# Graph layers on one core: edge steps as pairs of an edge tile and a block of 126 nodes, with block sums carried on VectorE

## The chip, the cores and the metric

One core of a Trainium2 chip runs the whole program in one launch. The metric is the device time of a run in microseconds (us). Engines are named as in the profile: PE is TensorE's matmul, PEld its weight load, DVE is VectorE, ACT is ScalarE, POOL is GpSimd, SP is SyncE, which here only issues DMAs.

## The reference

There are 12500 nodes with 128 features and 200000 edges, each with a source and a destination; the edges come sorted by destination. Two layers follow each other, each with a residual and a layer norm:

```python
# layer 0, a convolution: per edge a message of 8*32 values, summed by destination
xs1, xv1 = (x * a) @ w1            # per node; f0 in the kernel
w = silu(edge8 @ Wfc1) @ Wfc2      # per edge, 4*32 weights
m = products of w, xs1/xv1[src] and edge4     # 256 values per edge
mid = segment_sum(m, dst); x = layernorm(x + (mid * b) @ w2)
# layer 1, attention over edges and a self loop per node, 8 heads of 16
score = (q[src] * k[dst]) per head; alpha = softmax of score by dst
x1 = layernorm(x + segment_sum(v[src] * alpha, dst) @ Wo + bo)
x = layernorm(x + layernorm(x1 + gelu(x1 @ Wf1 + bf1) @ Wf2 + bf2))
```

The destinations (and so the number of edges of a node) are only known at run time.

## The kernel before

All values are 4-byte floats. The program is seven stages with a barrier between them, each with its own instruction stream per engine, joined by semaphores; the order within each engine is written out by hand.

**prepare** (L92 on) reads the destinations as 1568 tiles of 128 edges. In each tile the edges of one destination are a run. From comparisons of neighbours it derives a rank for each edge within its tile (`g.rel`), the rank of each tile's first run (`g.rank0`), where runs break (`g.reset`) and whether a tile's first run continues the one of the tile before (`g.keep`). 98 gathers on POOL (L285) fetch, for each node, the tile in which its run ends, from which the index tables `sum_idx`, `k_idx` and `chain_idx` are computed. Beside it PE and ACT compute `f0` for 98 blocks of 128 nodes (L405, L435).

**edge_convolution** walks 392 groups of 4 tiles; a half is 4 groups, 16 tiles. POOL issues one gather per tile, 128 rows of `f0` by source (L565), into four buffers. PE computes the edge weights from `attr` (L673, L682), ACT applies Silu (L577). DVE builds a one-hot of the rank for each tile (L633) and the messages (L638 to L658); PE multiplies one-hot and messages (L693), which gives the sum of each run; ACT copies PSUM into `out`, two buffers (L586), and SP stores 128 rows per tile to `sums0` (L522). SP also loads, once per half, the attributes and the source indices in one DMA each (L514, L516), two halves ahead.

**chain_sums** joins the runs that cross tile borders: first rows of all tiles are turned (PE, ACT), summed with a scan along the tiles (DVE, L821) and scattered to the node's row (POOL, L842). It runs once after each edge stage.

**finish_convolution** walks 14 chunks of 7 blocks of 128 nodes. POOL gathers the sums of each node by `sum_idx` (L989); PE, ACT and DVE apply the second weights, the norm and the q, v, k weights; POOL scatters the keys by run order to `k_runs` (L1010), so that the keys of a tile's runs lie in consecutive rows.

**edge_attention** has the same groups and halves. POOL gathers rows of q and v by source (L1259). SP loads per half the source indices (L1224), the reset rows (L1226) and, for each of the 16 tiles, reads the tile's first run number into a register (L1231, eight to a call) and copies 128 key rows from there (L1234); two halves are buffered. SP waits with `hold` (L66) until the half that used the buffers is done: its gathers, its scores (`e_diff`) and its key products. PE spreads the keys with the turned one-hot, DVE forms scores and maxima, ACT the exponentials, PE sums 144 values per run (L1438), ACT copies (L1289) and stores them from its own queue (L1296).

**finish_attention** is like the first one: 14 chunks, gathers of each node's sums on POOL (L1596) ahead of the roots of three norms (L1577 to L1582, also POOL), the joins and norms on DVE, the matrices of the feed-forward part on PE, Gelu, Identity and Exp on ACT.

## Time and profile before

| | us |
|---|---|
| median of 3 runs (5200.63 to 5212.82) | 5212.02 |
| span of the profiled execution, first to last instruction | 5215.3 |
| POOL busy | 3810.0 (73%) |
| PE busy | 3424.4 (66%) |
| DVE busy | 3225.9 (62%) |
| ACT busy | 1536.8 (29%) |

The profiled execution is one of its own, whose time is known only as its span; nothing of weight lies around that. Register, branch, semaphore and DMA-issuing instructions are not counted as busy, so SP has no line in this table: what it does is seen only in its queue's timeline and its waits. Spans of POOL are rough. DVE's and ACT's neighbouring instructions overlap by up to 0.1 us, so their busy times add up to a little more than the clock shows.

### The profile page before, as it was taken

What the parts mean: (1) busy time and instruction counts of PE and PEld (TensorE: products, weight loads), DVE (VectorE), ACT (ScalarE), POOL (GpSimd) and SP (SyncE); (2) the same over time, 40 slices, a digit from 0 to 9 for tenths busy, and PEclk for the clock granted to TensorE, in tenths of its full rate; (3) what the DMA queues carried; (4) which work ended last, traced back from release to release, by engine and by line L of the source; (5) the groups of instructions that cost most, each with busy time, mean ns of one, the idle gap of its engine ahead of it and who ended that gap; (6) DMA issues with size and microseconds to landing.
All of it is one profiled execution on the core that took longest, in us unless ns stands there. A gap on an engine that the chain in (4) does not pass through costs nothing. (4 is left out here: it accounts for less than half of the span.)

```text
span 5215.3 us, 84853 instructions
## 1 busy us (share of the span) xinstructions
PE 3424.4 (66%) x16820; PEld 2720.2 (52%) x16820; DVE 3225.9 (62%) x9695; ACT 1536.8 (29%) x3485; POOL 3810.0 (73%) x3859
## 2 busy tenths in 40 slices
PE   4477777777777777746556666665565665553876
PEld 3255555555555555534445555665555565552654
DVE  3466777777777777735445665665665665653775
ACT  2122222222222222223322222222222222222655
POOL 5677777777777777747767777777777777763775
PEclk7688989889888889868777787778888778886998
DMA  6366655555555555545457777777777777773221
GB/s 200 105 194 194 180 160 164 166 161 165 162 165 165 161 163 163 163 133 164 149 155 223 218 221 221 218 221 224 218 224 222 215 222 224 219 195 87 61 63 34
DMA packets 978461, 907.84 MB, mean 174 GB/s; under 512 B 132720, under 2 KB 891600, under 8 KB 978272
## 3 DMA queue, kind: packets, MB, share of 16 engines
q1 hardware_dynamic: 630752, 447.55, 27.9%
q0 software_dynamic: 140672, 343.98, 24.9%
q10 hardware_dynamic: 206976, 115.63, 7.3%
q8 instruction: 22, 0.36, 0.0%
q14 instruction: 39, 0.32, 0.0%
HBM read 516.99 MB, written 389.75 MB: 174 GB/s over the span
## 5 line engine op out<-in xcount | busy, mean ns | idle before, releaser
L565 POOL DMA_INDIRECT c_x<-table_f,c_idx x1568 | 1584.4, 1010 | 496.3 <-issue 438.6
L1259 POOL DMA_INDIRECT e_qv<-table_qv,e_idx x1568 | 1539.6, 982 | 490.3 <-issue 466.3
L693 PE MATMUL c_ps_s<-c_msg,c_hot 128*128 128x256 f32 x3136 | 928.7, 448 | 504.8 <-issue 420.7
L693 PEld LDWEIGHTS c_ps_s<-c_msg,c_hot 128*128 128x128 f32 x3136 | 654.3, 219 | 743.2 <-issue 639.3
L586 ACT ACTIVATE c_out<-c_ps_s 128x512 f32<-128x512 f32 x784 | 425.5, 595 | 1288.2 <-PE c_ps_s L693 1288.2
L1353 DVE TENSOR_TENSOR e_prod<-e_ps_k,e_qv 128x512 f32<-128x512 f32 x392 | 269.5, 687 | 631.9 <-DMA e_qv<-table_qv,e_idx 605.7
L1438 PE MATMUL e_ps_o<-e_rhs,e_hot 128*128 128x144 f32 x3136 | 504.7, 308 | 131.6 <-DVE e_rhs L1342 128.7
L1438 PEld LDWEIGHTS e_ps_o<-e_rhs,e_hot 128*128 128x128 f32 x3136 | 445.7, 206 | 170.4 <-issue 85.5
L1420 PE MATMUL e_ps_k<-e_keys,e_hot_t 128*128 128x128 f32 x3136 | 510.1, 316 | 7.7 <-DMA e_keys<-table_k_runs 6.3
L638 DVE TENSOR_TENSOR c_vy<-c_x,y 128x384 f32<-128x384 f32 x392 | 219.1, 559 | 477.2 <-DMA c_x<-table_f,c_idx 476.7
L1420 PEld LDWEIGHTS e_ps_k<-e_keys,e_hot_t 128*128 128x128 f32 x3136 | 480.4, 234 | 8.3 <-issue 6.7
L1289 ACT ACTIVATE e_out<-e_ps_o 128x288 f32<-128x288 f32 x784 | 279.0, 408 | 640.8 <-PE e_ps_o L1438 465.4
L682 PE MATMUL c_ps_w<-w_mix,c_hid 128*128 128x256 f32 x1568 | 461.6, 422 | 0.9 <-ACT c_hid L577 0.9
L1456 PE MATMUL e_ps_s<-ident,e_score 128*128 128x128 f32 x98 | 46.4, 473 | 604.1 <-DVE e_score L1358 604.1
L633 DVE TENSOR_SCALAR c_hot<-column,rel 128x128 f32<-128x128 f32 x1568 | 361.8, 311 | 127.2 <-DVE c_msg L658 120.3
L682 PEld LDWEIGHTS c_ps_w<-w_mix,c_hid 128*128 128x128 f32 x1568 | 344.1, 220 | 65.0 <-ACT c_hid L577 2.4
L1332 DVE TENSOR_SCALAR e_hot<-column,rel 128x128 f32<-128x128 f32 x1568 | 352.7, 305 | 23.1 <-PEq L86 16.8
L1409 PE MATMUL e_ps_t<-ident,e_hot 128*128 128x128 f32 x1568 | 307.3, 330 | 66.7 <-DVE e_hot L1332 66.7
L1342 DVE TENSOR_TENSOR e_rhs<-e_qv,e_rhs 128x512 f32<-128x512 f32 x392 | 252.4, 685 | 153.4 <-ACT e_rhs L1279 153.4
L1456 PEld LDWEIGHTS e_ps_s<-ident,e_score 128*128 128x128 f32 x98 | 17.9, 182 | 625.0 <-DVE e_score L1358 333.6
L673 PE MATMUL c_ps_h<-c_attr,w_hidden 16*128 16x256 f32 x784 | 282.1, 439 | 7.7 <-DMA c_attr<-in_edge_t 7.7
L1409 PEld LDWEIGHTS e_ps_t<-ident,e_hot 128*128 128x128 f32 x1568 | 224.4, 169 | 108.8 <-DVE e_hot L1332 94.9
(240 smaller groups left out, 4988.0 us busy)
## 6 DMA issues: line engine op xcount, KB each, us to landing
table_sums<-c_out SPq DMA_DIRECT2D x392, 512.0 KB
table_sums<-e_out ACTq DMA_DIRECT2D x392, 288.0 KB
e_keys<-table_k_runs SPq DMA_DIRECT2D x1568, 64.0 KB
c_x<-table_f,c_idx POOLq DMA_INDIRECT x1568
e_qv<-table_qv,e_idx POOLq DMA_INDIRECT x1568
c_attr<-in_edge_t SPq DMA_DIRECT2D x98, 128.0 KB
table_chains<-none SPq DMA_DIRECT2D x49, 256.0 KB
table_resets<-reset SPq DMA_DIRECT2D x8, 1568.0 KB
```

The costliest lines, as they stand in the source:

```text
L565: gp.indirect_dma_start(x_src[:, u % 4, k, :], None, g.f0, bass.IndirectOffsetOnAxis(ap=idx[:, h, c:c + 1], axis=0)).then_inc(gathered[u % ...
L586: last = nc.scalar.activation(out[:, u % 2, 2 * m:2 * m + 2, :], ps_s[u % 2][m][:, :].rearrange("p (k w) -> p k w", k=2), ACT.Copy)
L633: last = v.tensor_scalar(hot[:, b, k, :], g.column[:, :], g.rel[:, bass.ds(j * QT + k, 1)], None, ALU.is_equal)
L673: nc.tensor.matmul(ps_h[u % 2][:, 0:2 * P], g.w_hidden[q:q + 16, :], attr[q:q + 16, u // 4, :], start=True, stop=True).then_inc(hidden, 1)
L682: last = nc.tensor.matmul(ps_w[u % 2][:, 2 * pair:2 * pair + 2, :], hid[:, u % 2, P * pair:P * pair + P], g.w_mix[:, :, :], start=True, st ...
L693: last = nc.tensor.matmul(ps_s[u % 2][k // 2][:, W0 * (k % 2):W0 * (k % 2) + W0], hot[:, u % 2, k, :], msg[:, u % 2, k, :], start=True, st ...
L1259: gp.indirect_dma_start(qv[:, h, c, :], None, g.qv, bass.IndirectOffsetOnAxis(ap=idx[:, h, c:c + 1], axis=0)).then_inc(gathered[h][q], 16)
L1289: last = nc.scalar.activation(out[:, u % 2, 2 * m:2 * m + 2, :], ps_o[m][:, 0:2 * W1].rearrange("p (k w) -> p k w", k=2), ACT.Copy)
L1332: last = v.tensor_scalar(hot[:, h, QT * q + k, :], g.column[:, :], g.rel[:, bass.ds(j * QT + k, 1)], None, ALU.is_equal)
L1409: last = nc.tensor.transpose(ps_t[u % 2][:, k, :], hot[:, h, QT * q + k, :], g.ident[:, :])
L1420: last = nc.tensor.matmul(ps_k[u % 2][:, k, :], hot_t[:, u % 2, k, :], keys[:, h, QT * q + k, :], start=True, stop=True)
L1438: last = nc.tensor.matmul(ps_o[k // 2][:, W1 * (k % 2):W1 * (k % 2) + W1], hot[:, h, QT * q + k, :], rhs[:, h, QT * q + k, :], start=True, ...
```

## The change

An edge step is now a pair of an edge tile and a block of 126 nodes that it touches: S = 1664 steps (104 halves of 16, 416 groups) instead of 1568 tiles. A tile that touches two blocks is run twice. Within a step the one-hot goes by the node's place in its block (rows 1 to 126; in the attention row 0 stands for the tile's first destination where it continues from the tile before), no longer by rank. Steps of one block follow each other, and DVE adds to each step's sums those of the step before if it is the same block (`g.same_block`, `add_group` and `add`); so the last step of a block holds the sums of its nodes in order, and finishing stages read them with plain copies.

- prepare: works on steps; 13 gathers fetch rows of 770 words per tile (sources, destinations, attributes of 4, neighbours) from `tiles`; PE turns them; SP stores tables of steps. The 98 gathers and the three index tables go.
- edge_convolution: the one-hot is made on ACT (four Abs with a bias from `neg_rel`, one Relu); ACT's copies out of PSUM go; DVE gets four scalar_tensor_tensor per group, each after the one before. SP fetches the half's tile numbers, reads 16 of them into registers and copies 8 attribute rows per step. `chains0` and its clearing go, and the first chain stage with it.
- finish_convolution and finish_attention: 25 chunks of 4 blocks of 126 nodes. Sums are copied by SP, a row number per block read into a register; keys are stored by SP in node order; POOL's gathers and scatters go. In finish_attention two small DVE operations mark empty nodes, the Gelu runs in 4 steps of 512 columns per chunk instead of 8 of 448.
- edge_attention: SP reads two numbers per step and issues two copies per step, 126 rows of keys and one row; the numbers come by a DMA per half (`fetch`). The one-hot is one instruction per group; ACT's copies go; DVE gets four additions per group.
- chain_sums runs once, for the attention, over 13 columns of 128 steps.

```diff
-NB = -(-N_NODES // P)
-NP = NB * P
 HALF = 16
-T = -(-N_EDGES // (P * HALF)) * HALF
-assert T // (4 * 8) * 2 == NB
-EP = T * P
-NH = T // HALF
-TP, TC = 112, T // 112
-LEAD = 2 * P
+TILES = -(-N_EDGES // P)
+BLK = 126
+NB = -(-N_NODES // BLK)
+NP = NB * BLK
+S = -(-(TILES + NB - 1) // P) * P
+SC = S // P
+NH = S // HALF
+NF = -(-N_NODES // P)
+CHF = 7
+NCHF = NF // CHF
+assert S % 32 == 0 and NF == CHF * NCHF and S // 32 * 2 >= NB
 MUL, HID, HEADS, HD, FF = 32, 64, 8, 16, 512
 W0 = 8 * MUL
 W1 = C + 2 * HEADS
-AUX = P + 1
-CH = 7
+ROW = 2 * P + 4 * P + 2
+CH = 4
 NCH = NB // CH
+FAR = 1.0e6
 BIG = 1.0e30
 EPS = 1e-5
...
+            gp.wait_ge(tidx_ok, 1)
+            for c in range(SC):
+                gp.indirect_dma_start(tl[:, c, :], None, a["tiles"],
+                                      bass.IndirectOffsetOnAxis(ap=tidx[:, c:c + 1], axis=0)
+                                      ).then_inc(tiles_in, 16)
...
+            def fetch(i, h):
+                sp.dma_start(tile_of[:, h, :], g.rows[0:1, bass.ds((i * 2 + h) * HALF, HALF)]
+                             ).then_inc(tile_in[h], 16)
+
+            def load(i, h, more=True):
 
                 if not (isinstance(i, int) and i == 0):
                     hold(sp, hidden, i * U + 4 * h - 4, passed)
                     for q in range(4):
                         hold(sp, gathered[q], 16 * QT * (2 * i + h - 1), passed)
-                sp.dma_start(attr[:, h, :], a["edge8_t"][bass.ds(i * 2 + h, 1), :, :].rearrange("o p n -> p (o n)")
-                             ).then_inc(attr_in[h], 16)
-                sp.dma_start(idx[:, h, :], a["src_t"][bass.ds(i * 2 + h, 1), :, :].rearrange("o p n -> p (o n)")
-                             ).then_inc(idx_in[h], 16)
+                sp.dma_start(idx[:, h, :], g.src[:, bass.ds((i * 2 + h) * HALF, HALF)]).then_inc(idx_in[h], 16)
+                hold(sp, tile_in[h], 16 * (i + 1), passed)
+                for k0 in range(0, HALF, 8):
+                    _, nos = nc.values_load_multi_w_load_instructions(
+                        tile_of[0:1, h, k0:k0 + 8], engines=(mybir.EngineType.SP,), min_val=0, max_val=TILES - 1)
+                    for k, no in enumerate(nos, k0):
+                        row = 32 * (k // QT) + 8 * (k % 2)
+                        col = P * (k % QT // 2)
+                        sp.dma_start(attr[row:row + 8, h, col:col + P],
+                                     a["attr"][bass.ds(no, 1), :, :].rearrange("o f e -> (o f) e")
+                                     ).then_inc(attr_in[h][k // QT], 16)
+                if more:
+                    fetch(i + 1, h)
 
             def store(i, u):
                 j = i * U + u
-                hold(sp, staged, j + 1, passed)
+                hold(sp, added, QT * (j + 1), passed)
                 sp.dma_start(table[:, bass.ds(j * QT, QT), :], out[:, u % 2, :, :]).then_inc(stored[u % 2], 16)
 
-            def clear(i):
-
-                sp.dma_start(g.chains0[bass.ds(i * 2 * P, 2 * P), :].rearrange("(h p) w -> p h w", p=P),
-                             g.none0[:, :].unsqueeze(1).broadcast_to([P, 2, W0])).then_inc(cleared, 16)
-
+            def step(i, u, more=True):
+                if not early(i, u, 2):
+                    store(*back(i, u, 2))
+                if u % 4 == 3 and not late(i, u, U):
+                    load(i + 1, u // 4, more)
+
+            fetch(0, 0)
+            fetch(0, 1)
             load(0, 0)
...
+            def one_hot(i, u):
+
+                j, b = i * U + u, u % 2
+                for k in range(QT):
+                    last = nc.scalar.activation(apart[:, b, k, :], g.column[:, :], ACT.Abs,
+                                                bias=g.neg_rel[:, bass.ds(j * QT + k, 1)])
+                last.then_inc(apart_ok, 1)
                 if not early(i, u, 2):
-                    act.wait_ge(stored[u % 2], 16 * (4 * i + (u - 2) // 2 + 1))
-                for m in range(2):
-                    last = nc.scalar.activation(out[:, u % 2, 2 * m:2 * m + 2, :],
-                                                ps_s[u % 2][m][:, :].rearrange("p (k w) -> p k w", k=2), ACT.Copy)
...
+            def add_group(i, u, k):
+
+                j, b = i * U + u, u % 2
+                if k == 0 and not early(i, u, 2):
+                    v.wait_ge(stored[b], 16 * (4 * i + (u - 2) // 2 + 1))
+                if not (early(i, u, 1) and k == 0):
+                    v.wait_ge(added, j * QT + k)
+                before = out[:, b, k - 1, :] if k else out[:, 1 - b, QT - 1, :]
+                v.scalar_tensor_tensor(out[:, b, k, :], before, g.same_block[:, bass.ds(j * QT + k, 1)],
+                                       ps_s[b][k // 2][:, W0 * (k % 2):W0 * (k % 2) + W0], ALU.mult,
+                                       ALU.add).then_inc(added, 1)
+
+            v.memset(out[:, 1, QT - 1, :], 0.0).then_inc(zeroed, 1)
+            v.wait_ge(zeroed, 1)
             groups(v, step)
+            for u in range(U - 2, U):
+                v.wait_ge(summed, NG - U + u + 1)
...
-def chain_sums(nc, g, rows, table, width, name, heads, own):
...
+                    until(sp, mid_turned, 2 * (c - 1), passed)
+                    _, lasts = nc.values_load_multi_w_load_instructions(
+                        g.own_row[0:1, bass.ds(c * CH, CH)], engines=(mybir.EngineType.SP,), min_val=0, max_val=S)
+                    for k, row in enumerate(lasts):
+                        sp.dma_start(own[:, b, k, :], g.sums0[bass.ds(row * P, P), :]).then_inc(own_ok[b], 16)
...
+                    sp.dma_start(rows(g.k, c), keys[NODES, b, :, :]).then_inc(keys_out[b], 16)
...
+            def load(i, u, more=True):
 
                 h = u // 4
                 if not early(i, u, U):
                         hold(sp, gathered[h][q], 16 * QT * i, passed)
                     hold(sp, diff_ok, 2 * i + h - 1, passed)
                     hold(sp, keyed, i * U + u - 4, passed)
-                sp.dma_start(idx[:, h, :], a["src_t"][bass.ds(i * 2 + h, 1), :, :].rearrange("o p n -> p (o n)")
-                             ).then_inc(idx_in[h], 16)
+                sp.dma_start(idx[:, h, :], g.src[:, bass.ds((i * 2 + h) * HALF, HALF)]).then_inc(idx_in[h], 16)
                 sp.dma_start(reset[:, h, :, :],
                              g.resets[bass.ds((i * 2 + h) * HALF, HALF), :, :, :].rearrange("t h m e -> (t h) m e")
                              ).then_inc(reset_in[h], 16)
+                hold(sp, rows_in[h], 16 * (i + 1), passed)
                 for k0 in range(0, HALF, ROWS):
-                    t0 = (i * 2 + h) * HALF + k0
-                    _, first = nc.values_load_multi_w_load_instructions(
-                        g.rank0[0:1, bass.ds(t0, ROWS)], engines=(mybir.EngineType.SP,), min_val=0, max_val=NP)
-                    for k, row in enumerate(first, k0):
-                        sp.dma_start(keys[:, h, k, :], g.k_runs[bass.ds(row, P), :]).then_inc(keys_in[h][k // QT], 16)
-
-            def step(i, u):
+                    _, bases = nc.values_load_multi_w_load_instructions(
+                        rows_of[0:1, h, 0, k0:k0 + ROWS], engines=(mybir.EngineType.SP,), min_val=0, max_val=NP - BLK)
+                    _, firsts = nc.values_load_multi_w_load_instructions(
+                        rows_of[0:1, h, 1, k0:k0 + ROWS], engines=(mybir.EngineType.SP,), min_val=0, max_val=NP - 1)
+                    for k, (base, first) in enumerate(zip(bases, firsts), k0):
+                        sp.dma_start(keys[1:1 + BLK, h, k, :], g.k[bass.ds(base, BLK), :]
+                                     ).then_inc(keys_in[h][k // QT], 16)
+                        sp.dma_start(keys[0:1, h, k, :], g.k[bass.ds(first, 1), :]).then_inc(keys_in[h][k // QT], 16)
+                if more:
+                    fetch(i + 1, h)
+
...
+                v.tensor_tensor(hot[:, h, QT * q:QT * q + QT, :], g.column[:, :].unsqueeze(1).broadcast_to([P, QT, P]),
+                                g.rel1[:, bass.ds(j * QT, QT)].unsqueeze(2).broadcast_to([P, QT, P]),
+                                ALU.is_equal).then_inc(hot_ok, 1)
+
+            def add(i, u, m):
+
+                j, b = i * U + u, u % 2
+                v.wait_ge(summed, 2 * j + m + 1)
+                if m == 0 and not early(i, u, 2):
+                    v.wait_ge(stored[b], 16 * (4 * i + (u - 2) // 2 + 1))
+                for k in (2 * m, 2 * m + 1):
+                    if not (early(i, u, 1) and k == 0):
+                        v.wait_ge(added, j * QT + k)
+                    before = out[:, b, k - 1, :] if k else out[:, 1 - b, QT - 1, :]
+                    v.scalar_tensor_tensor(out[:, b, k, :], before, g.same_block[:, bass.ds(j * QT + k, 1)],
+                                           ps_o[m][:, W1 * (k % 2):W1 * (k % 2) + W1], ALU.mult,
+                                           ALU.add).then_inc(added, 1)
 
             def weigh(i, u):
...
-                if not early(i, u, 1):
-                    pe.wait_ge(staged, j)
-                for k in range(QT):
-                    last = nc.tensor.matmul(ps_o[k // 2][:, W1 * (k % 2):W1 * (k % 2) + W1],
-                                            hot[:, h, QT * q + k, :], rhs[:, h, QT * q + k, :],
-                                            start=True, stop=True)
-                last.then_inc(summed, 1)
+                for m in range(2):
+                    if not early(i, u, 1):
+                        pe.wait_ge(added, QT * (j - 1) + 2 * m + 2)
+                    for k in (2 * m, 2 * m + 1):
+                        last = nc.tensor.matmul(ps_o[m][:, W1 * (k % 2):W1 * (k % 2) + W1],
+                                                hot[:, h, QT * q + k, :], rhs[:, h, QT * q + k, :],
+                                                start=True, stop=True)
+                    last.then_inc(summed, 1)
...
+                    _, lasts = nc.values_load_multi_w_load_instructions(
+                        g.own_row[0:1, bass.ds(c * CH, CH)], engines=(mybir.EngineType.SP,), min_val=0, max_val=S)
+                    for k, row in enumerate(lasts):
+                        sp.dma_start(own[:, b, k, :], g.sums1[bass.ds(row * P, P), :]).then_inc(own_ok[b], 16)
+                    sp.dma_start(chain[NODES, b, :, :], rows(g.chains1, c)).then_inc(chain_ok[b], 16)
+                    sp.dma_start(values[NODES, b, :, :], rows(g.qv, c)[:, :, C:2 * C]).then_inc(values_ok[b], 16)
...
-                    until(gp, own_ok[b], 16 * CH * (pair - 1), passed)
-                    gp.tensor_copy(idx[:, b, :], g.sum_idx[:, bass.ds(c * CH, CH)]).then_inc(idx_ok, 1)
-                    until(gp, idx_ok, c - 1, passed)
-
-                    until(gp, acc_ok, c - 1, passed)
-                    for k in range(CH):
-                        gp.indirect_dma_start(own[:, b, k, :], None, g.sums1,
-                                              bass.IndirectOffsetOnAxis(ap=idx[:, b, k:k + 1], axis=0)
-                                              ).then_inc(own_ok[b], 16)
                 root(0, i, u, 1)
```

## Rows read from the trace of the kernel before

**Rows 1.** Busy time by stage: preparation, convolution, chain, finish, attention, chain, finish.

```profile
0.00:189.00 189.00, 58.77 (x280) 48.72 (x280) 67.12 (x137) 34.97 (x100) 102.87 (x120) 0.66 0.53 151
189.00:2270.00 2081.00, 1569.27 (x5487) 1119.96 (x5486) 1469.75 (x5092) 575.64 (x1176) 1584.42 (x1568) 0.88 0.56 167
2270.00:2322.00 52.00, 12.56 (x56) 9.97 (x56) 6.85 (x2) 12.27 (x56) 26.34 (x28) 0.53 0.39 113
2322.00:2657.00 335.00, 189.81 (x882) 135.42 (x882) 154.37 (x449) 101.79 (x196) 228.70 (x237) 0.77 0.46 148
2657.00:4705.00 2048.00, 1252.04 (x8134) 1149.63 (x8134) 1216.41 (x3136) 553.29 (x1373) 1539.82 (x1569) 0.79 0.77 217
4705.00:4774.00 69.00, 20.89 (x92) 12.62 (x92) 20.68 (x12) 16.33 (x85) 26.88 (x30) 0.55 0.19 53
4774.00:5215.00 441.00, 321.04 (x1890) 243.93 (x1890) 290.72 (x868) 242.49 (x499) 300.94 (x307) 0.88 0.23 62
```

**Rows 2.** Gathers on POOL: duration min/median/max in ns, first and last start in us.

```profile
L565 POOL DMA_INDIRECT c_x<-table_f,c_idx x1568: 940/947/2430, 189.0 to 2249.9; - x196
...
L1259 POOL DMA_INDIRECT e_qv<-table_qv,e_idx x1568: 942/946/1752, 2660.0 to 4676.2; - x196
```

**Rows 3.** SP's queue: what it waited for; us in total, times, longest us.

```profile
SPq L66 <- ACT c_out L586: 1590.3, 387, 15.1
...
SPq L66 <- DVE e_diff L1378: 326.2, 95, 3.7
```

**Rows 4.** Timeline of SP's queue in the attention: start us, us, instruction.

```profile
4004.32 0.33 SPq L1224 DMA_DIRECT2D e_idx<-in_src_t  x1
...
4008.05 12.01 SPq L1234 DMA_DIRECT2D e_keys<-table_k_runs  x16
...
4024.13 0.35 SPq L1224 DMA_DIRECT2D e_idx<-in_src_t  x1
...
4027.91 10.81 SPq L1234 DMA_DIRECT2D e_keys<-table_k_runs  x16
```

**Rows 5.** SP's register reads and DMAs: duration min/median/max in ns, first and last start.

```profile
L1231 SPq SEQ_ASSERT  x8: 18/18/18, 4006.1 to 4007.8; - x8
L1231 SPq TENSOR_LOAD <-rank x1: 529/529/529, 4005.3 to 4005.3; - x1
...
L1234 SPq DMA_DIRECT2D e_keys<-table_k_runs x8: 332/333/367, 4008.1 to 4011.7; - x8
...
L200 SPq DMA_DIRECT2D w_hidden<-in_wfc x8: 280/295/536, 6.5 to 9.1; - x8
```

**Rows 6.** Timeline of DVE over one group of the convolution.

```profile
1200.11 0.98 DVE L633 TENSOR_SCALAR c_hot<-column,rel 128x128 f32<-128x128 f32 x4 [0.27 <-DVE c_msg L658]
1201.75 0.56 DVE L638 TENSOR_TENSOR c_vy<-c_x,y 128x384 f32<-128x384 f32 x1 [0.66 <-DMA c_x<-table_f,c_idx]
...
1204.30 0.28 DVE L658 TENSOR_TENSOR c_msg<-c_ps_w,c_dot 128x128 f32<-128x128 f32 x1
```

**Rows 7.** DMA sizes and us from issue to landing; ACT's table load and f0 pass.

```profile
table_qv<-d_qvk SPq DMA_DIRECT2D x14, 896.0 KB, 4.3
...
out<-f_res SPq DMA_DIRECT2D x14, 448.0 KB, 3.3
...
L577 ACT ACT_TABLE_LOAD  x1: 1283/1283/1283, 185.9 to 185.9; - x1
...
L405 ACT ACTIVATE f<-ps_prep,a_s x98: 358/368/402, 34.4 to 99.7; 128x128 f32<-128x128 f32 x98
```

**Rows 8.** Timeline of both finishing stages: the same instruction, one chunk apart.

```profile
2481.38 0.37 SPq L965 DMA_DIRECT2D d_x<-in_x_rows  x1
...
2504.78 0.37 SPq L965 DMA_DIRECT2D d_x<-in_x_rows  x1
...
4973.47 2.78 DVE L1705 TENSOR_TENSOR f_y<-f_y,f_vecs 128x896 f32<-128x896 f32 x1 [2.96 <-ACT f_y L1727]
...
5001.77 2.85 DVE L1705 TENSOR_TENSOR f_y<-f_y,f_vecs 128x896 f32<-128x896 f32 x1 [3.01 <-ACT f_y L1727]
```

More of the change, by code:

```diff
@@ L619, in step @@
                 done = [0]
+                there = not early(i, u, 2)
                 def sig(ins):
@@ L1316, in _ @@
             copy_back(NG // U - 1, 4)
-            for u in range(4, U):
-                store(NG // U - 1, u - 1)
-                stage(NG // U - 1, u)
-            store(NG // U - 1, U - 1)
+            for u in range(2, U):
+                store(NG // U - 1, u)
             for b in range(2):
```

1179 lines of the change are left out of this document (583 added, 596 removed).

## Prediction

> **What bounds the kernel now.** I read the stage windows first [rows 1]: convolution edges take 2081 us and attention edges 2048 us of 5215.3, so the outcome is decided there. Next the gathers [rows 2]: one takes 0.947 us on POOL in the median, and 1568 of them run from 189.0 to 2249.9 and from 2660.0 to 4676.2, one per 1.315 and 1.287 us; gathers and the step to the next fill POOL. DVE is busy 71% and 59% of these stages, PE 75% and 61% [rows 1], and both have to wait for gathers. So POOL sets the pace: 21.0 us per 16 tiles (a half) in the convolution, 20.6 in the attention.
>
> The queue that this change loads is SP's, which the busy table doesn't count. Its waits [rows 3] say how much room it has: in the convolution it waits 1590 us for ACT's copies (two instructions per half, four stores); in the attention only 326 us for the scores, 3.3 us per half. Its timeline shows why [rows 4]: of the 19.8 us between two index loads (4004.32, 4024.13) this load alone takes from 4004.3 to 4020.1. Nothing waits for it yet, because its 15.8 us are less than POOL's 20.6.
>
> **The price of SP's work** [rows 4, 5]. Eight key copies start between 4008.1 and 4011.7: 0.514 us each, 0.33 of it the DMA instruction, the rest address registers. An 8-row copy measures 0.295 instead of 0.333, so 0.48 with its registers. Reading 8 row numbers into registers costs a load of 0.53 us and 8 asserts 0.25 us apart (4006.1 to 4007.8): with its first instruction 2.7 us. The run of 16 copies is 12.01 us once and 10.81 once: less 16 x 0.514 = 8.2, the call in its middle took 3.8 or 2.6, as a load that follows copies can take 1.75 us. I take 0.3 us more than the minimum for such a load.
> By the Trainium skill (DMA: Bandwidth & Descriptors, Latency and other measured facts) a tensor_load has a floor of about 600 ns; the row has 529 ns, so the trace is slightly below it. With 0.6 for each load the attention's sum below would be 0.5 us a half shorter.
>
> **Edge attention, part by part.** S is 1664 steps, 104 halves instead of 98. Removed: per-group stage copies on ACT (two per group). Moved: one-hot becomes one DVE instruction of 512 columns, about 0.6 us instead of 4 x 0.22; four additions of 144 columns are added, some 0.3 us each and one pair in a row, 1.4 us with waits. DVE's 3.1 us of busy time a group (1216/392) [rows 1] becomes some 4.2, against 5.2 for POOL: no bound. SP per half: six holds 0.45; index, reset, and row fetch 3 x 0.53 = 1.6; 32 row numbers in 8 calls of 4, each 0.64 + 4 x 0.25 = 1.65, and three of them behind copies +0.3: 14.1; 16 block copies x 0.514 = 8.2; 16 single-row copies x 0.514 = 8.2 (7.7 by the 8-row price); clearing, loop and the added hold 0.6. Sum 33.1 us. Every item is in order on one queue and none overlaps another, so this exceeds POOL's 4 x 5.2. Two buffers of 16 tiles don't help: the next half's load starts when this one ends. 104 x 33.1 = 3440, with fill and drain 3460 us; before 2048. Bounds: single-row copies at 0.45 and loads at 0.53 give 31.2 (3260); every load behind copies at 1.75 and 0.55 a copy give 37.5 (3920).
>
> **Edge convolution.** DVE loses the one-hot (0.98 us and the 0.27 before it) [rows 6] and gains four multiply-adds of 256 columns: 384 columns last 0.56 and 128 last 0.28, overlapping by 0.08, so 0.34, plus about 0.06 for a register operand: 1.6 us. From 1201.75 to 1204.58 is 2.8; with the wait at its head and tail a step is 4.9 us, under POOL's 5.2. ACT: three instructions a group average 0.49 [rows 1]; six would be 2.9 us: no bound. But each half now has 16 attribute copies on SP: holds 0.35, index 0.57, hold 0.07, two calls of 8 numbers 2.7 + 3.0, copies 16 x 0.495 = 7.9, row fetch 0.5: 15.1 us, where two DMAs stood. SP's own sum, 15.1 + 4 stores x 0.65, is 17.9 and fits in 21. What doesn't fit is the order. The stores of the sums stand on the same queue, out has two buffers, and DVE's addition for group j waits until the store of j-2 has landed. During the 15.1 us DVE finishes two groups and stops in the third. The chain of a half is then: load 15.1; hold and register work 0.3; issue to landing of the store 3.3 (the output store [rows 7], the nearest row: 448 KB against 512 KB; 896 KB take 4.3); DVE from first to fourth addition 3.5; one full step 4.9; next store 0.6: 27.7 us. 104 x 27.7 = 2880, with ends 2900; before 2081. Bounds: a load of 13.8 and a landing of 3.0 give 26 (2720); load 17.5 with slow loads and landing 4.3 give 31 (3240). POOL meanwhile fills its four buffers and stops; it is hidden. Clearing chains0 and the stage copies cost nothing before and bring nothing.
>
> The one-hot's Abs and Relu run beside Silu. The trace loads a table once for Silu and Copy over 392 groups, 1.283 us [rows 7]. By the Trainium skill (ScalarE: Activation LUTs, Table sets) cheap functions such as relu and abs are in every set, so no load is added. If two were needed per group, ACT would take 5.5 us a group: below the 27.7/4 of the chain, but over DVE's 4.9 in the two unblocked steps, some +130 us.
>
> **The rest.** Preparation, 189 us: 98 gathers of rank rows give way to 13 of tile rows (17 us at 1.3 each), but the 98-block f0 pass stays (65 us, from 34.4 to 99.7) [rows 7], and it is interleaved with transposes, some 12 DVE passes of 1664 columns (by the 384 columns in 0.56 us about 1.9 us each) and 13 ACT copies: about 130 us (105 to 165). The first chain stage goes: -52. Finishing the convolution [rows 8]: a chunk of 7 blocks takes 23.4 us, POOL is busy 229 of 335 us [rows 1] with its 14 indirect DMAs. With these gone PE's own path is next: 189.8/14 = 13.6 us a chunk, at 4/7 7.7, plus three waits for ACT's copies, 2.3: 10 us x 25 + 20 = 270 (230 to 330). SP's 6 us a chunk here are covered. The second chain keeps its shape: 67. Finishing attention: a chunk takes 28.3 us [rows 8], seven gathers stand before the norm's root on POOL. Afterwards DVE's round is 290.7/14 = 20.8 us x 4/7 = 11.9, plus fixed parts that don't shrink (small operations, waits on each other, two more, the wait for the root): 17.5. 25 x 17.5 + 25 = 460 (400 to 520). Twice as many table loads, 1.28 each, lie in it.
>
> **Sum:** 130 + 2900 + 270 + 3460 + 67 + 460 = 7287, say 7290 us. It is made against the span of 5215.3; the median of the three runs is 5212.0, 3 us away, which changes nothing. A measurement of this kernel can tell 0.3%, 16 us.
>
> **Rivals.** (A) SP binds attention, not the convolution: the four queued stores and POOL's slack absorb the load. For: SP's sum of 17.9 is below 21. Against: two buffers cover 10 us, not 15. 7290 - 2900 + 104 x 21.2 + 20 = 6612. (B) SP is dearer: most register loads at 1.75, copies on one row at more than 0.514, table loads on ACT: upper bounds, 3920 and 3240 less what coincides: 7950. (C) SP binds nowhere, as if register loads ran beside the DMAs; POOL still binds with 6% more gathers: 130 + 2209 + 270 + 2170 + 67 + 460 = 5306, 1.7% slower; its place is the pace of rows 2. (D) The faster side: C, with gathers at 1.24 us each instead of 1.29 and 1.31, since DVE's one-hot no longer runs beside them, and the finishing stages at their low ends: 130 + 2090 + 230 + 2100 + 67 + 400 = 5017. It decides only if a half's SP work in the attention is under 20 us, that is a key copy and its number under 0.6 together; the rows have 0.514 + 0.25 and the count doubles. That the change does not do what it says: it would need fewer than 32 copies a half, and the loop has two per step.
>
> **How the numbers follow.** Forecast 0.74; A 0.09; B 0.09; C 0.04; D 0.04. The range reaches to A below and into B above: 6600 to 7850, leaving out C, D and part of B. Faster 0.04, within 0.3% 0.01 (between C and D), slower 0.95.
>
> **What would show it.** In the attention, SP without a wait, 32 key copies a half, index loads 33 us apart; DVE waiting for keys by way of PE, POOL waiting for DVE. In the convolution, stores in bursts of two after each load, DVE's first addition waiting some 7 us for a store once per half, halves 27.7 us apart. Finishing stages at 270 and 460, preparation 130. I am wrong if gathers still run back to back at 1.3 us in either stage.

## The result and the profile after

The changed kernel takes 7178.61 us (median of 4 runs, 7170.78 to 7181.97) where the kernel before takes 5210.28 beside it: 1.378 times as long, 95% interval 1.377 to 1.380. Forecast were 7290 us and a range of 6600 to 7850.

The stage windows of the kernel after, the same seven stages as [rows 1] less the first chain (start:end, length, then busy time and count of PE, PEld, DVE, ACT, POOL, then PE clock, DMA share, GB/s):

```profile
0.00:120.50 120.50, 62.74 (x332) 52.04 (x332) 53.84 (x82) 44.24 (x112) 16.94 (x36) 0.88 0.57 173
120.50:3103.00 2982.50, 1737.35 (x5824) 1239.11 (x5824) 1840.92 (x5409) 944.39 (x2497) 1622.40 (x1664) 0.77 0.38 117
3103.00:3336.00 233.00, 167.46 (x900) 119.65 (x900) 130.43 (x475) 104.01 (x200) 32.63 (x52) 0.94 0.57 167
3336.00:6693.00 3357.00, 1776.04 (x8632) 1573.03 (x8632) 1762.83 (x3746) 315.82 (x625) 1658.77 (x1667) 0.68 0.49 141
6693.00:6757.50 64.50, 20.39 (x86) 12.14 (x86) 21.64 (x12) 15.56 (x79) 12.64 (x13) 0.55 0.12 43
6757.50:7176.50 419.00, 317.86 (x1900) 236.32 (x1900) 327.64 (x1150) 271.24 (x520) 261.75 (x378) 0.92 0.26 68
```

The edge stages grew by 901 us (convolution, 2081 before) and 1309 us (attention, 2048 before). Everything else together fell by 249 us: preparation 189 to 120.5, the first chain's 52 gone, the first finish 335 to 233, the second chain 69 to 64.5, the last finish 441 to 419. No engine in this table is busy for more than 62% of either edge stage (DVE 1840.92 of 2982.50); POOL, which had set the pace at 76 and 75%, is at 54 and 49%. The engine that sets the time isn't in the table.

SP's queue in the convolution, timeline (start us, us, instruction). This is one half of 16 steps:

```profile
1508.14 12.70 SPq L574 DMA_DIRECT2D table_sums<-c_out  x4
1521.50 0.38 SPq L557 DMA_DIRECT2D c_idx<-table_src  x1
1525.35 10.29 SPq L565 DMA_DIRECT2D c_attr<-in_attr  x16
1535.83 0.23 SPq L548 DMA_DIRECT2D c_tile_of<-table_rows  x1
1536.83 12.37 SPq L574 DMA_DIRECT2D table_sums<-c_out  x4
1549.95 0.37 SPq L557 DMA_DIRECT2D c_idx<-table_src  x1
```

From 1521.50 to 1536.06 SP fetches and can store nothing; then come four stores; the next half begins at 1549.95, after 28.45 us. DVE's timeline, its first and fourth addition after the stop and those of the next group (in brackets the idle time ahead and who ended it):

```profile
1511.66 0.48 DVE L724 SCALAR_TENSOR_TENSOR c_out<-c_out,same_block,c_ps_s 128x256 f32<-128x256 f32 x1 [9.08 <-DMA table_sums<-c_out]
...
1514.91 0.48 DVE L724 SCALAR_TENSOR_TENSOR c_out<-c_out,same_block,c_ps_s 128x256 f32<-128x256 f32 x1
...
1516.53 0.48 DVE L724 SCALAR_TENSOR_TENSOR c_out<-c_out,same_block,c_ps_s 128x256 f32<-128x256 f32 x1
...
1519.77 0.48 DVE L724 SCALAR_TENSOR_TENSOR c_out<-c_out,same_block,c_ps_s 128x256 f32<-128x256 f32 x1
```

DVE sat idle for 9.08 us until a store landed. The stores had begun at 1508.14, 3.5 us before that addition. SP's queue in the attention, one half again, with the turn of its loop at the end:

```profile
5005.22 0.37 SPq L1125 DMA_DIRECT2D e_idx<-table_src  x1
5005.77 0.34 SPq L1126 DMA_DIRECT2D e_reset<-table_resets  x1
5009.36 0.39 SPq L1136 DMA_DIRECT2D e_keys<-table_k  x1
5009.95 0.24 SPq L1138 DMA_DIRECT2D e_keys<-table_k  x1
5010.37 0.32 SPq L1136 DMA_DIRECT2D e_keys<-table_k  x1
...
5019.80 0.23 SPq L1138 DMA_DIRECT2D e_keys<-table_k  x1
5023.16 0.36 SPq L1136 DMA_DIRECT2D e_keys<-table_k  x1
...
5033.47 0.23 SPq L1138 DMA_DIRECT2D e_keys<-table_k  x1
5034.23 0.67 SPq L1114 DMA_DIRECT2D e_rows_of<-table_rows  x1
5035.12 0.46 SPq L1147 DMA_DIRECT2D table_chains<-none  x1
5039.44 0.39 SPq L1125 DMA_DIRECT2D e_idx<-table_src  x1
```

A block copy and a first-row copy take 0.91 us together (a pair of the middle; the first, behind a read, takes 1.01, from 5009.36 to 5010.37), eight numbers read into registers cost a gap of 3.36 us between two copies (5019.80 to 5023.16; 0.41 of it is the copy's own), and SP has no long wait: from the clearing at 5035.12 to the next index load 4.3 us pass, but the six semaphore waits ahead of that load stand at the end of them, from 5038.7 on, and last 0.02 us each. What the queue and the engines waited for (us in total, times, longest us), SP first:

```profile
SPq L71 <- DVE c_out L724: 1062.6, 211, 8.9
```

and the engines:

```profile
POOL e_qv L1176 <- DMA e_idx<-table_src: 1196.8, 104, 26.0
DVE c_out L724 <- DMA table_sums<-c_out: 939.1, 103, 13.6
```

SP has no wait of the attention among its long ones: that of [rows 3] for the scores (326.2 us) is gone. POOL waits once in each of the 104 halves, 11.5 us on average, for an index load that stands in SP's queue. In the convolution DVE waits 103 times for a store, 9.1 us each.

### The profile page after: what moved, and what is told of

Read it like the earlier page. It is cut to its first block and busy times, and to the rows that moved or that the text cites. A ratio compares the mean times of both kernels' runs of the same rounds, so it can differ in the third digit from the quotient of the medians.

```text
span 7176.5 us, 117888 instructions
## 1 busy us (share of the span) xinstructions
PE 4081.8 (57%) x17674; PEld 3232.3 (45%) x17674; DVE 4137.3 (58%) x10874; ACT 1695.3 (24%) x4033; POOL 3605.1 (50%) x3810
## 5 line engine op out<-in xcount | busy, mean ns | idle before, releaser
L1176 POOL DMA_INDIRECT e_qv<-table_qv,e_idx x1664 | 1658.0, 996 | 1683.8 <-DMA e_idx<-table_src 1196.8
L1347 PE MATMUL e_ps_k<-e_keys,e_hot_t 128*128 128x128 f32 x3328 | 734.1, 390 | 1376.1 <-issue 1012.1
L724 DVE SCALAR_TENSOR_TENSOR c_out<-c_out,same_block,c_ps_s 128x256 f32<-128x256 f32 x1664 | 790.9, 475 | 939.6 <-DMA table_sums<-c_out 939.1
L1347 PEld LDWEIGHTS e_ps_k<-e_keys,e_hot_t 128*128 128x128 f32 x3328 | 637.9, 286 | 1493.4 <-issue 1410.9
L1366 PE MATMUL e_ps_o<-e_rhs,e_hot 128*128 128x144 f32 x3328 | 738.6, 387 | 145.9 <-DVE e_rhs L1259 141.1
L1366 PEld LDWEIGHTS e_ps_o<-e_rhs,e_hot 128*128 128x128 f32 x3328 | 669.2, 278 | 189.2 <-issue 178.3
L1249 DVE SCALAR_TENSOR_TENSOR e_out<-e_out,same_block,e_ps_o 128x144 f32<-128x144 f32 x1664 | 601.6, 362 | 215.1 <-DMA table_sums<-e_out 61.0
L628 ACT ACTIVATE c_hid<-c_ps_h 128x256 f32<-128x256 f32 x416 | 159.8, 384 | 1986.0 <-PE c_ps_h L744 1920.3
L1270 DVE TENSOR_TENSOR e_prod<-e_ps_k,e_qv 128x512 f32<-128x512 f32 x416 | 286.2, 688 | 582.7 <-PE e_ps_k L1347 581.0
L1188 ACT ACTIVATE e_hot_t<-e_ps_t 128x512 f32<-128x512 f32 x416 | 247.5, 595 | 1477.1 <-PE e_ps_t L1336 1338.8
L635 ACT ACTIVATE c_apart<-column,neg_rel 128x128 f32<-128x128 f32 x1664 | 526.0, 390 | 0.0
L641 ACT ACTIVATE c_hot<-c_apart,one 128x512 f32<-128x512 f32 x416 | 300.2, 722 | 37.2
L744 PE MATMUL c_ps_h<-c_attr,w_hidden 16*128 16x256 f32 x832 | 295.0, 434 | 11.5 <-DMA c_attr<-in_attr 11.5
```

Of the source, the lines that this page charges most:

```text
L635: last = nc.scalar.activation(apart[:, b, k, :], g.column[:, :], ACT.Abs, bias=g.neg_rel[:, bass.ds(j * QT + k, 1)])
L641: nc.scalar.activation(hot[:, b, :, :], apart[:, b, :, :], ACT.Relu, bias=g.one[:, 0:1], scale=-1.0).then_inc(hot_ok, 1)
L724: v.scalar_tensor_tensor(out[:, b, k, :], before, g.same_block[:, bass.ds(j * QT + k, 1)], ps_s[b][k // 2][:, W0 * (k % 2):W0 * (k % 2) + ...
L744: nc.tensor.matmul(ps_h[u % 2][:, 0:2 * P], g.w_hidden[q:q + 16, :], attr[q:q + 16, u // 4, :], start=True, stop=True).then_inc(hidden, 1)
L1176: gp.indirect_dma_start(qv[:, h, c, :], None, g.qv, bass.IndirectOffsetOnAxis(ap=idx[:, h, c:c + 1], axis=0)).then_inc(gathered[h][q], 16)
L1249: v.scalar_tensor_tensor(out[:, b, k, :], before, g.same_block[:, bass.ds(j * QT + k, 1)], ps_o[m][:, W1 * (k % 2):W1 * (k % 2) + W1], ALU ...
```

## The experiments

My theory: SP's queue is the bound in both edge stages, in the attention by the amount of its work, in the convolution by its order (the stores stand behind the fetching). The rivals: DVE's additions, the amount of SP's work in the convolution too, or work that hides behind other waits. Stage times below are read from each kernel's own stage windows. The first seven kernels below ran once each; the differences read from them are over 400 us.

**First rows left out.** The single-row copies and the sixteen numbers read for them are left out; what isn't computed is the key of a tile's first node where that node lies in an earlier block.

```
-                    _, firsts = nc.values_load_multi_w_load_instructions(
-                        rows_of[0:1, h, 1, k0:k0 + ROWS], ...)
...
-                        sp.dma_start(keys[0:1, h, k, :], g.k[bass.ds(first, 1), :]).then_inc(...)
```

> The changed kernel without the 16 single-row key copies of a half and without the 16 numbers read for them. It leaves out the key row of a tile's first destination where it continues from the tile before. Theory (SP's own instructions bind the attention, 32.1 us a half): 16 copies at 0.41 and four calls at 1.35 us go, 12 us, so SP needs 20.1 and POOL binds again at 20.7 a half; the attention falls from 3357 to about 2190 us, the run from 7179 to about 6010. Rival 1 (the time is in the key transfers or in the longer DVE additions, not in SP's issuing): under 150 us gained, about 7050.

Measured: 6030.03 us. Stage window of the attention:

```profile
3338.40:5547.00 2208.60, 1490.38 (x8632) 1301.88 (x8632) 1748.96 (x3746) 315.88 (x625) 1668.30 (x1667) 0.82 0.75 213
```

The attention falls by 1148 us to 21.2 us a half, and SP again waits for the scores (254.5 us in its list of waits, 98 times). DVE does all its additions in this kernel, so they aren't the attention's bound.

**Only the copies left out.** As before, but the sixteen numbers are still read.

```
-                        sp.dma_start(keys[0:1, h, k, :], g.k[bass.ds(first, 1), :]).then_inc(...)
```

> As e1, but the 16 numbers are still read into registers; only the copies are left out (the same key row is missing). Theory (every instruction of SP counts in order): SP needs 25.5 us a half, the attention takes about 2680 us, the run about 6500, half way between. Rival 2 (what hurts is the single-row transfer, which runs on one DMA engine): all of e1's gain is here already, about 6010. Rival 1: about 7050.

Measured: 6650.45 us, 150 more than what I expected. The attention's window and the turn of its loop:

```profile
3335.00:6166.00 2831.00, 1613.36 (x8632) 1410.49 (x8632) 1756.09 (x3746) 315.83 (x625) 1644.17 (x1667) 0.74 0.59 167
...
5035.52 0.46 SPq L1146 DMA_DIRECT2D table_chains<-none  x1
5043.11 0.37 SPq L1125 DMA_DIRECT2D e_idx<-table_src  x1
```

So without the sixteen copies 526 us go, 5.1 us a half, where their pace in the timeline, 16 x 0.41, makes 6.6. What is missing is at the loop's turn, once in two halves: from the clearing to the next index load 6.3 to 7.6 us pass here (median 6.9, 22 turns between 4000 and 5200 us), and 3.9 to 4.3 in the changed kernel (median 4.0, 19 turns). The register loads keep their durations (medians 563 and 304 ns, 552 and 304 in the changed kernel). Why the turn grows, no row shows. The numbers are worth at least 622 us, more than the copies, though no byte of the kernel's data moves by them.

**Four output buffers in the convolution.** DVE's additions and the stores rotate over four tiles in place of two.

```
-        out = sb("c_out", [P, 2, QT, W0])
+        out = sb("c_out", [P, 4, QT, W0])
...
-                if k == 0 and not early(i, u, 2):
-                    v.wait_ge(stored[b], 16 * (4 * i + (u - 2) // 2 + 1))
+                if k == 0 and not early(i, u, 4):
+                    v.wait_ge(stored[u % 4], 16 * (2 * i + u // 4))
```

> The changed kernel with four buffers of sums in the convolution instead of two; SP's instructions and their order are the same. Theory (DVE stops because a store stands behind SP's load of about 15 us and two buffers cover two groups): four buffers cover 20 us, POOL binds again at 21.2 us a half, the convolution falls from 2982 to about 2230 us, the run to about 6430. Rival 3 (SP's work as such, or DVE with its chained additions, binds the convolution): less than 200 us gained, about 7000 or more.

Measured: 6386.14 us. The convolution's window:

```profile
119.10:2312.50 2193.40, 1636.54 (x5824) 1166.89 (x5824) 1834.18 (x5409) 944.15 (x2497) 1647.62 (x1664) 0.89 0.52 159
```

789 us go with no instruction fewer. SP's wait for DVE falls from 1062.6 to

```profile
SPq L71 <- DVE c_out L725: 94.6, 81, 4.8
```

so SP works some 20 of the 21 us of a half: its amount fits, but by 1 us and not by the 3 that my 17.9 left.

**The same copies in two parts, in the kernel before.** Each copy of 128 key rows becomes two of 64.

```
-    sp.dma_start(keys[:, h, k, :], g.k_runs[bass.ds(row, P), :]).then_inc(keys_in[h][k // QT], 16)
+    sp.dma_start(keys[0:64, h, k, :], g.k_runs[bass.ds(row, 64), :]).then_inc(...)
+    sp.dma_start(keys[64:P, h, k, :], g.k_runs[bass.ds(row + 64, 64), :]).then_inc(...)
```

> The kernel before, with each copy of 128 key rows issued as two of 64 rows: same bytes, same numbers read, 32 copies a half instead of 16. Theory (issuing on SP binds once a half of it passes 20.6 us): SP's 15.8 us become 24.2, the attention goes from 2048 to about 2400, the run from 5210 to about 5560. Rival (copies are paid by bytes, or SP's work is hidden): 5210 within 30 us.

Measured: 6082.74 us, 523 us over what I expected. The direction stands: sixteen more copies on SP slow the attention from 2048 to 2919 us, with the same bytes. The size was missed because a DMA instruction of 64 rows isn't one of 128. Its durations (min/median/max ns), 333 before [rows 5]:

```profile
L1234 SPq DMA_DIRECT2D e_keys<-table_k_runs x1568: 468/469/1382, 2656.4 to 5538.8; - x196
```

With 32 copies at the 0.66 us that they are apart, a half has 21.0 us of copies; the stage's 29.8 us leave 8.8 for the rest.

**The load spread out.** The sixteen attribute copies of a half go out in four parts, one after each store; two output buffers as in the changed kernel.

```
-            def load(i, h, more=True):
+            def load(i, h, more=True, parts=range(4)):
...
-                for k0 in range(0, HALF, 8):
+                for k0 in (QT * part for part in parts):
...
-                if u % 4 == 3 and not late(i, u, U):
-                    load(i + 1, u // 4, more)
+                part = (u - 3) % 4
+                if u >= 3 and not late(i, u, U):
+                    load(i + 1, (u - 3) // 4, more, (part,))
+                if u < 3 and not early(i, u, U):
+                    load(i, 1, last_more, (part,))
```

> The changed kernel with one edit: in the edge convolution SP fetches the attribute rows of a half in four parts of four, one part between each two stores, in place of all sixteen between two pairs of stores. The number of DMAs, of register reads and of output buffers stays. Theory (it is the order on SP's queue that costs the convolution its 28.5 us per 16 steps, since a store stands behind 15 us of fetching; SP's whole work there is some 18 us and fits beside the gathers): the convolution falls from 2982 us to what four output buffers gave, 2193, or a little over, since four short fetches each with its own register read cost more than two long ones: 2190 to 2300 us, the run 6390 to 6500 us. Rival (SP's amount of work is the bound, and four buffers only let it run ahead): at least 2700 us, the run 6900 us or more.

Measured: 6408.87 us. The convolution and the attention:

```profile
119.30:2337.90 2218.60, 1735.93 (x5824) 1233.21 (x5824) 1834.42 (x5409) 944.22 (x2497) 1684.70 (x1664) 0.86 0.53 157
2569.40:5925.10 3355.70, 1762.28 (x8632) 1560.60 (x8632) 1763.42 (x3746) 315.62 (x625) 1654.34 (x1667) 0.68 0.49 141
```

The attention, which the edit doesn't touch, takes what it took (3357). Every fetch and store is still on the same queue, with two register loads more a half, and 764 of the 789 us come back. It is the order that costs.

**No comparison with bounds.** The numbers are read but not compared; this concerns 16 numbers of a half in the convolution and 32 in the attention.

```
+    ..., skip_runtime_bounds_check_because='rows come from prepare')
```

> The changed kernel with one edit: the numbers that SP reads into registers in the two edge stages are no longer compared with their bounds; loads and DMAs stay. In the trace each number read has a register operation of 147 ns and an assertion of 18 ns behind it besides the load. Theory (everything on SP's queue counts, one after the other): 0.17 to 0.25 us less for each of 32 numbers of a half in the attention (5.3 to 8 us of 32.1), so the stage falls from 3357 us by 550 to 830; in the convolution 16 numbers of a half lie in the chain load, store, addition: 2.6 to 4 us of 28.5, so 270 to 415 us less of 2982. The run 5935 to 6360 us, most likely 6150. Rival (the checks pass while the queue waits for the loads or for its DMA descriptors anyway): within 100 us of 7180.

Measured: 5761.74 us, further down than I expected. Convolution and attention:

```profile
119.50:2676.40 2556.90, 1734.85 (x5824) 1237.42 (x5824) 1840.47 (x5409) 944.51 (x2497) 1624.71 (x1664) 0.81 0.46 136
2907.50:5276.10 2368.60, 1571.83 (x8632) 1346.91 (x8632) 1759.18 (x3746) 315.94 (x625) 1658.76 (x1664) 0.80 0.70 199
```

426 us less is 4.1 us a half or 0.26 a number; 988 us less is 9.5 us a half or 0.30 a number. The SP timeline of the attention has the two parts of it:

```profile
4010.62 0.45 SPq L1150 DMA_DIRECT2D table_chains<-none  x1
4012.30 0.38 SPq L1126 DMA_DIRECT2D e_idx<-table_src  x1
...
4017.72 0.23 SPq L1141 DMA_DIRECT2D e_keys<-table_k  x1
4019.04 0.36 SPq L1139 DMA_DIRECT2D e_keys<-table_k  x1
```

The gap for eight numbers is 1.32 us in place of 3.36, so 0.255 a number, 8.2 us a half. And from the clearing at the loop's turn to the next index load it is 1.7 us in place of 4.3 (5035.12 to 5039.44), 1.3 us a half. Together 9.5, what the stage lost. Why the turn is shorter, no row shows; fewer instructions in the loop alone don't do it, as it grew to 6.9 us when sixteen copies went. SP still has no wait for the scores in this stage, so it binds it at 22.8 us a half.

**What rows cost.** The sixteen block copies of a half get 1, 4, 8, 16, 24, 32, 48, 62, 64, 66, 80, 96, 112, 120, 124 and 126 rows; rows left out are not copied.

> The changed kernel with one edit in the attention: the sixteen block copies of a half have 1, 4, 8, 16, 24, 32, 48, 62, 64, 66, 80, 96, 112, 120, 124 and 126 rows in place of 126 each (the rows left out are not copied, so those edges' keys are not the right ones). It measures what a DMA instruction costs SP by its number of rows. Theory A (the price goes by the shape, as 469 ns for 64 rows beside 333 ns for 128 suggested): the copies of 62 to 66 rows or of 64 alone take some 0.47 us, 126 rows 0.32, one row 0.23; the half stays within 1 us of 32.1 and the run within 110 us of 7180. Rival B (469 ns was the price of two copies into one tile in turn, or of a table of another kind; rows do not matter): every copy from 8 rows up takes 0.28 to 0.33 us.

Measured: 7164.9 us. Seven of SP's sixteen copies of a half, in the order of that list:

```profile
5012.68 0.33 SPq L1137 DMA_DIRECT2D e_keys<-table_k  x1
...
5014.51 0.24 SPq L1137 DMA_DIRECT2D e_keys<-table_k  x1
...
5018.30 0.61 SPq L1137 DMA_DIRECT2D e_keys<-table_k  x1
...
5019.60 0.30 SPq L1137 DMA_DIRECT2D e_keys<-table_k  x1
...
5020.48 0.33 SPq L1137 DMA_DIRECT2D e_keys<-table_k  x1
...
5026.80 0.33 SPq L1137 DMA_DIRECT2D e_keys<-table_k  x1
...
5027.72 0.26 SPq L1137 DMA_DIRECT2D e_keys<-table_k  x1
```

These have 32, 62, 64, 66, 80, 120 and 124 rows. 64 rows cost 0.61 us, with 62 on one side at 0.24 and 66 on the other at 0.30. It isn't the place in the list: in the changed kernel the copies at the places of 62, 66 and 124 rows take 0.32 like the others, and the one at the place of 64, first behind a register read, 0.36. So the price goes by the shape, as theory A had it, but for 64 rows alone, and it doesn't rise with the rows: 16 rows take as long as 126. Rival B falls with 62, 64 and 124 rows. The other prices follow the largest number up to 16 that divides the rows: 0.24 us where it is 2 (62 rows), 0.25 and 0.26 at 4 (4 and 124 rows), 0.28 at 8, 0.30 at 11 (66 rows), 0.32 at 14 (126 rows), 0.32 to 0.33 at 15 and 16; that is read off this one list and not tested further. Why 64 rows take 0.61 here and took 0.47 in the kernel before stays open: standing first behind a read added only 0.02 there (0.49 at 4009.59). The copies start on partition 1 here and on 0 and 64 there; whether that matters, no run shows.

**Both costs off the queue, nothing left out.** Four output buffers; and thirteen gathers between the node update and the attention write the first key row of each step to a table.

```
+    for c in range(SC):
+        gp.indirect_dma_start(found[:, c, :], None, g.k,
+                              bass.IndirectOffsetOnAxis(ap=g.first_idx[:, c:c + 1], axis=0)).then_inc(found_in, 16)
...
+    sp.dma_start(g.k_first.rearrange("(c p) w -> p c w", p=P), found[:, :, :]).then_inc(stored, 16)
...
+    sp.dma_start(keys[0:1, h, :, :], g.k_first[bass.ds((i * 2 + h) * HALF, HALF), :].unsqueeze(0)).then_inc(first_in[h], 16)
-    _, firsts = nc.values_load_multi_w_load_instructions(rows_of[0:1, h, 1, k0:k0 + ROWS], ...)
...
-    sp.dma_start(keys[0:1, h, k, :], g.k[bass.ds(first, 1), :]).then_inc(...)
```

> The changed kernel with both costs on SP's queue taken away and nothing left out of what it computes: the edge convolution has four output buffers in place of two; and between the node update and the edge attention thirteen gathers of 128 rows write the first key row of every step to a table in DRAM, so that the attention fetches the sixteen first rows of a half with one DMA and reads one number a step, eight a call. Theory (both costs were SP's queue and nothing else, and they add up): convolution 2193 us as with four buffers alone, attention 2208 us as with the first rows left out, 25 to 45 us for the new table: 7180 - 789 - 1149 + 35 = 5277 us, range 5230 to 5340, so 0.5 to 2% over the kernel before, whose 94 steps fewer in each edge stage are what is left between them. Rival (one DMA of sixteen rows into one partition lands late, or the stages hold each other up once both are fast): 5400 us or more.

Measured: 5247.68 us (5 runs) beside 5212.88, ratio 1.0066 with an interval of 1.0052 to 1.0079. (The expectation says 94 steps fewer before; it is 96, 1568 against 1664.) Convolution, first finish, new table, attention:

```profile
118.60:2301.90 2183.30, 1646.84 (x5824) 1173.60 (x5824) 1837.04 (x5409) 944.10 (x2497) 1640.53 (x1664) 0.89 0.51 160
2301.90:2538.10 236.20, 169.09 (x900) 120.54 (x900) 130.40 (x475) 104.06 (x200) 32.62 (x52) 0.93 0.56 165
2538.10:2561.50 23.40, 0.00 (x0) 0.00 (x0) 0.00 (x0) 0.00 (x0) 12.43 (x13) 0.50 0.25 74
2561.50:4762.40 2200.90, 1474.14 (x8632) 1291.69 (x8632) 1748.64 (x3746) 315.65 (x625) 1663.09 (x1664) 0.84 0.74 214
```

Against the kernel before: +102 and +153 us in the edge stages, which 96 steps at 1.3 us of gather each (125 us a stage) come near to; +23 for the table; -70, -52, -99, -3 and -23 in the rest: +31 between the spans.

**The two cheapest edits together.** Four output buffers and no comparison with bounds; the first rows are copied one by one.

> The changed kernel with the two cheapest edits together: four output buffers in the convolution, and no comparison of the read numbers with their bounds in both edge stages; the attention still copies the first rows one by one. Theory (one queue, two separate costs): the convolution as with four buffers alone, 2193 us or a little less, in place of the 2531 us that it took without the comparisons and with two buffers; the attention as without the comparisons alone, 2332 us, since it has nothing of the convolution's edit: 5760 - 340 = 5420 us, range 5380 to 5440. Rival (the two edits remove the same time, because shorter fetches already let the stores out): over 5600 us.

Measured: 5384.33 us, ratio 1.0342 (1.0326 to 1.0358). Convolution 2167.1 us, attention 2376.0 us: the two edits remove different time, and the attention, which still has 32 copies a half, stays bound by SP at 22.8 us a half: SP has no wait for the scores there, and POOL waits 209.4 us for its index loads.

**The table of first keys without comparison.**

> The kernel with the table of first keys and four output buffers, and in it no comparison of the read numbers with their bounds. Theory (SP's queue binds neither edge stage there any more, and what is left is POOL's row of 1664 gathers a stage, 2153 and 2163 us or 1.29 to 1.30 us a gather): a further 16 x 0.3 = 5 us off SP's half changes nothing: 5248 us within 15. Rival (SP's fetching still delays indices or keys at the head of a half): 50 us or more less, some 5190 us, which would be under the kernel before.

Measured: 5248.47 us, ratio 1.0077 (1.0063 to 1.0090), the same as with the comparison. SP's waits for DVE's additions, 74.6 us with the comparison, become 672.5 in its list, so the time saved on SP goes into waiting. POOL's groups (busy us, mean ns, idle before):

```profile
L1203 POOL DMA_INDIRECT e_qv<-table_qv,e_idx x1664 | 1670.0, 1004 | 521.1 <-issue 490.3 <-DMA e_idx<-table_src 20.5 <-DVE e_rhs L1286 10.4
L618 POOL DMA_INDIRECT c_x<-table_f,c_idx x1664 | 1645.6, 989 | 586.4 <-issue 491.9 <-DMA c_idx<-table_src 94.6
```

Nearly all idle time ahead of a gather is POOL's own issue, 0.3 us each, and little of it waits for indices. The gathers run back to back, 1664 from 125.5 to 2277.3 us and from 2558.9 to 4734.7: 1.29 and 1.31 us each, the pace of before [rows 2].

## Why the prediction was right, and where its sizes were off

**The bound.** That SP's queue would take POOL's place in both edge stages was the step on which 6360 of the 7287 us hung. It held. Leaving the comparisons out, with every copy and byte still there, brings the attention from 3357 to 2369 us, and without the first rows it takes 2209; the convolution goes from 2982 to 2193 with the same instructions on SP and two more buffers. Rival A (the convolution not bound by SP) would have had 2225 us there, C and D gathers back to back; B would have had 3920 and 3240.

**Edge attention, 3460 predicted, 3357 measured.** A half takes 32.3 us (3357/104) against 33.1. In the timeline above, the half of 34.2 us has 15.3 us of copies (predicted 16.4), 12.3 us of reading numbers (14.1), 1.1 us for index and reset (1.1), and from the last copy to the next index load 5.6 us (5033.88 to 5039.44); in the half ahead of it that way is 1.65 us, so 3.6 on average where my sum had 1.6. (That is the later, longer half of the two in the loop; the average half is 32.3.) Three terms were off, then: a copy of one row follows at 0.41 us instead of 0.514, below even my lower bound of 0.45; two calls of four cost 3.07 us instead of 3.3 to 3.6; and the turn of the loop, which I had at 0.6 with the clearing, hid most of both: -1.1 - 1.8 + 2.0 = -0.9. That the half came within 1 us is in part luck. The upper bound of 37.5 us comes out at 36.7 (3840 us) if the 0.3 us of its three loads behind copies, which the 14.1 hold already, aren't counted again; nothing hangs on it.

**Edge convolution, 2900 predicted, 2982 measured.** The chain was 27.7 us and is 28.7 from store to store (1508.14 to 1536.83). Its links: load 15.1 against 14.6 (1521.50 to 1536.06); hold and registers 0.3 against 0.8; landing 3.3 against 3.5; a full step 4.9 against 4.9 (1511.66 to 1516.53); first to fourth addition 3.5 against 3.7; the next store and the way to the index load 0.6 against 1.3 (1520.25 to 1521.50). Each link is where the text put it. An addition lasts 0.475 us, not 0.34 plus 0.06, which the step absorbed. DVE's wait was given as some 7 us and is 9.1. SP's own sum was said to be 17.9 and is about 20: "fits in 21" was right with a third of the room that I gave it.

**The rest.** Preparation 130 against 120.5, first finish 270 against 233 (lower end 230), second chain 67 against 64.5, last finish 460 against 419 (lower end 400): 90 us too dear together. The sizes that missed are those of a chunk: in the first finish 8.5 us (SP's loads of d_x at 3113.10 and 3309.08, 23 chunks apart) where I had 10, in the last some 15.2 (the same instruction of DVE at 6813.32 and 6828.51) where I had 17.5. No experiment was made on why. The convolution's +82, the attention's -103 and these -90 are the difference between 7287 and the span of 7176.5: the near hit of the sum is partly errors of both signs.

**Signs named ahead.** No SP wait in the attention, 32 copies a half, DVE waiting for keys by way of PE (581.0 us, 210 times), stores in twos after each load (1508.14 and 1508.90, then one each at 1515.61 and 1520.47) and DVE's wait once a half are there. "Index loads 33 us apart" are 30.2 and 34.2 in turn. One sign was wrong: POOL does not wait for DVE in the attention but for its own indices (1196.8 us, 104 times), because the index load stands first in a load of SP that begins only when the last one ends. It is the same queue, seen one instruction earlier.

**Two rules.** ACT's profile has one table load in the whole convolution (L628, 1283 ns), with Silu, Abs and Relu in turn. The Trainium skill (ScalarE: Activation LUTs, Table sets), by which relu and abs need no load of their own, agrees with it. The register loads of L1133 in the attention have durations of 299/304/679 ns (min/median/max) and those of L1131, behind copies, 463/552/1307. The Trainium skill (DMA: Bandwidth & Descriptors, Latency and other measured facts) gives a tensor_load a floor of about 600 ns; the measurement decides, and a second load close behind the first takes half of that. The estimate that the prediction works out from this figure of the Trainium skill (DMA: Bandwidth & Descriptors, Latency and other measured facts), a sum 0.5 us a half shorter, comes out at 0.3: eight loads at 0.6 us in place of 0.64.

## What to carry to other kernels

A busy table shows no queue: when a change turns a bulk transfer into one small transfer per step, count every instruction of it on the queue that issues it (here 0.41 to 0.51 us for each copy with an address of its own and 0.38 for each number read and compared, against 1.3 us of gather per step). Ask then what stands behind that block in the same queue, as stores that were ready waited here and cost 789 us until they had two more buffers or a place between the fetches. Rows that each step needs can be put into a table once (23 us here) and fetched with one DMA for 16 steps.

## What the runs showed of the hardware

The issue time of a DMA instruction on SP, for rows of 512 bytes, is not monotonic in its rows: one row 228 ns, 4 rows 250, 16, 32 and 48 rows 320 to 330, 62 rows 240, 64 rows 470 in one kernel and 610 to 630 in another, 66 rows 300, 80 to 120 rows 320 to 330, 124 rows 260, 126 rows 322. One comparison of a read number with its bounds costs SP 0.255 us, 0.165 of it in the two instructions that the profile shows. Dropping 48 of them for each 16 steps took 1417 us, 20%, off the changed kernel. PE's granted clock, a mix of its two levels (1.2 and 2.4 GHz) in each of these stages, was 0.77 and 0.68 in the edge stages of the changed kernel and 0.89 and 0.84 in those of the version with the table, with the same matmuls and PE busy for 58 and 53% against 75 and 67%.
